# Attention's results turned by VectorE instead of TensorE, with new orders of work, in a macaron block on eight cores

## The diff under test

Where TensorE turned the weighed values, VectorE now does it with its own transpose of a 128 x 512 region, which turns each 32 x 32 square in its place. It reads the accumulation bank and writes `pv_sb`; the denominators and the division read that, and the division writes `o_tok` in an order of columns by squares. A second VectorE transpose, of 128 x 128, gives `oT`. Its rows are then in another order, and the output weights are loaded in four parts that bring their rows into the same one. The instructions and banks of the old turns are gone. Some masks wait for a step of VectorE in addition, and `wo_mean` waits for all four parts of the load. The banks and the order of all engines' lists are new, some steps go from one engine to another, and the numbers of `keep_clock` products differ. The bank tables and parts of the lists are left out of the diff here.

```diff
...
-        s_xdeq = Signal("x_quantised", "GGGGGVGG")
+        s_xdeq = Signal("x_quantised", "GGGGVVGV")
...
-        s_hdiv = Signal("h_divided", "GGGGGGVGVG")
+        s_hdiv = Signal("h_divided", "GGGGVGGGGV")
...
-        s_hdeq = Signal("h_quantised", "GVGVGGGGGV")
+        s_hdeq = Signal("h_quantised", "GVGVGGGGVV")
...
-        s_xrs = Signal("x_scale_back", "GGGGGVGG")
+        s_xrs = Signal("x_scale_back", "G" * 8)
...
-        s_xTe = Signal("xq_evacuated", "AAAAVAAA")
+        s_xTe = Signal("xq_evacuated", "AAAAVVAA")
...
-        s_hTe = Signal("h_evacuated", "AAAAAAAVAA")
+        s_hTe = Signal("h_evacuated", "AAAAAAAVVV")
...
-        s_rot = Signal("rotated", "VGVG")
+        s_rot = Signal("rotated", "VVGV")
...
-        s_qTe = Signal("qT_evacuated", "AVVV")
+        s_qTe = Signal("qT_evacuated", "AVVA")
...
-        s_pve = Signal("pv_evacuated", "V-V-V-A")
-        s_pvT = Signal("pv_transposed", "P-P-P-P")
+        s_pve = Signal("pv_evacuated", "VVVV")
         s_den = Signal("denominators", "VVVV")
         s_odiv = Signal("o_ready", "VVVV")
-        s_oT = Signal("o_transposed", "PPPP")
-        s_oTe = Signal("oT_evacuated", "VAVA")
+        s_oTe = Signal("oT_evacuated", "VVVV")
...
+        weighed = lambda t: cols(pv_sb, t, J * P).rearrange("p (j b c) -> p j b c", j=J, c=ROWS)
+        parted = lambda t: cols(rden, t, H).rearrange("p (j b) -> p j b", j=J).unsqueeze(3)
+        by_square = lambda t: cols(o_tok, t, D).rearrange("p (b j c) -> p j b c", b=P // ROWS, j=J)
         group_probs = lambda m, g: cols(probs, m % RING * G + g, J * P)
         q_parts = lambda t: span(qp, t, H * ROWS).rearrange("p (n s c) -> p n s c", s=PARTS, c=HD)
...
         three_rows = lambda w: bass.AP(w.tensor, w.offset, [[P, P], [STEP_ROWS * P, FC], [1, P]])
+
+        group_rows = lambda g: bass.AP(w_o.tensor, w_o.offset + g * HD * D, [[G * HD * D, J], [D, HD], [1, D]])
         rows_of = lambda buf, n: cols(buf, n, FP).rearrange("p (c k) -> p c k", c=FC)
...
-            sp.dma_start(wo_sb[:, :], w_o).then_inc(l_wo, 16)
+            for g in range(G):
+                sp.dma_start(wo_sb[g * ROWS:(g + 1) * ROWS, :], group_rows(g)).then_inc(l_wo, 16)
...
+            def behind_vector(passed):
+
+                for raised, count in passed:
+                    pool.wait_ge(raised, count)
+
+            def hide_later(n, *passed):
                 t, pair = n // 2, n % 2
                 m = STEPS.index((t, t))
+                behind_vector(passed)
                 pool.wait_ge(*s_exp.done(2 * m + pair))
...
+            root_a(1); rope_sin(2); root_a(2); rope_cos(2); root_a(3); rotate(2); rope_sin(3)
+            hide_later(2, s_klo.done(2)); hide_later(3); rope_cos(3); hide_later(4, s_rot.done(3)); hide_later(5)
+            low_k(3); root_x(4); root_x(5); back_x(4); back_x(5); hide_later(6, s_xdeq.done(5))
+            hide_later(7, s_oTe.done(2)); root_x(6); back_x(6); dequantise(qx, 6); divide_blocks(qh, 5)
+            dequantise(qh, 4); root_x(7); divide_blocks(qh, 6); back_x(7); dequantise(qh, 5); dequantise(qh, 6)
+            divide_blocks(qh, 7); divide_blocks(qh, 8); dequantise(qh, 7)
...
-
             def wo_mean():
-                act.wait_ge(l_wo, 16)
+                act.wait_ge(l_wo, 16 * G)
                 act.activation(wo_scaled[:, :], wo_sb[:, :], ACT.Copy, scale=-1.0 / D,
                                accum_out=wo_less[:, 0:1]).then_inc(s_womean.of(0), 1)
...
             evac_k(1); exp(1); exp(2); exp(3); exp(4); exp(5); exp(6); exp(7); exp(8); exp(9); exp(10); exp(11)
-            evac_o(1); square_x(4); exp(12); magnify(qx, 4); square_x(5); exp(13); magnify(qx, 5); exp(14); exp(15)
-            exp(16); exp(17); exp(18); exp(19); evac_x(5); gate_tanh(4); square_x(6); gate_tanh(5); magnify(qx, 6)
-            load_table(2, ACT.Silu); evac_pv(6); evac_x(6); magnify(qh, 4); evac_o(3); silu(6); square_x(7)
-            magnify(qx, 7); magnify(qh, 5); evac_h(4); evac_x(7); magnify(qh, 6); evac_out(0); silu(7); silu(8)
-            silu(9); evac_h(5); magnify(qh, 7); magnify(qh, 8); evac_h(6); magnify(qh, 9); evac_out(1); evac_out(2)
-            evac_h(8); evac_h(9)
+            square_x(4); square_x(5); evac_q(3); magnify(qx, 4); magnify(qx, 5); exp(12); exp(13); exp(14)
+            gate_tanh(4); exp(15); square_x(6); gate_tanh(5); exp(16); magnify(qx, 6); exp(17); exp(18); exp(19)
+            magnify(qh, 4); evac_x(6); load_table(2, ACT.Silu); silu(6); evac_h(4); square_x(7); magnify(qh, 5)
+            evac_out(0); magnify(qx, 7); magnify(qh, 6); evac_x(7); silu(7); silu(8); silu(9); evac_h(5)
+            magnify(qh, 7); evac_h(6); magnify(qh, 8); magnify(qh, 9); evac_out(1); evac_out(2)
...
-            def evac_pv(n):
-                evac(s_pve, s_pv.done(LAST_STEP[n // 2]), n, pv_cols(cols(pv_sb, n // 2, J * P), n), pv_cols(bank(PV_BANK[n // 2]), n))
-
-            def evac_o(t):
-                evac(s_oTe, s_oT.done(t), t, cols(oT, t, D), bank(O_BANK[t], D))
-
-            def back_x(u):
-
-                dve.wait_ge(*s_rstd.done(u))
-                dve.wait_ge(*s_xscale.done(u))
-                dve.tensor_scalar(cols(xscale_r, u, XB), cols(xscale, u, XB), rstd[:, u:u + 1], None,
-                                  ALU.mult).then_inc(s_xrs.of(u), 1)
+            def turn_pv(t):
+
+                dve.wait_ge(*s_pv.done(LAST_STEP[t]))
+                dve.transpose(cols(pv_sb, t, J * P), bank(PV_BANK[t])).then_inc(s_pve.of(t), 1)
+
+            def turn_o(t):
+
+                dve.wait_ge(*s_odiv.done(t))
+                dve.transpose(cols(oT, t, D), cols(o_tok, t, D)).then_inc(s_oTe.of(t), 1)
...
-            weighed = lambda t: bank(PVT_BANK[t]).rearrange("p (j g c) -> p j g c", j=J, g=G)
-            parted = lambda t: cols(rden, t, H).rearrange("p (j g) -> p j g", j=J).unsqueeze(3)
-
             def denominators(t):
-                dve.wait_ge(*s_pvT.done(2 * t + (t in HALVED)))
+                dve.wait_ge(*s_pve.done(t))
                 dve.reciprocal(parted(t), weighed(t)[:, :, :, HD:HD + 1]).then_inc(s_den.of(t), 1)
             def divide_o(t):
                 dve.wait_ge(*s_den.done(t))
-                dve.tensor_tensor(cols(o_tok, t, D).rearrange("p (j g c) -> p j g c", g=G, j=J), weighed(t)[:, :, :, 0:HD],
-                                  parted(t).to_broadcast([P, J, G, HD]), ALU.mult).then_inc(s_odiv.of(t), 1)
+                dve.tensor_tensor(by_square(t), weighed(t)[:, :, :, 0:HD],
+                                  parted(t).to_broadcast([P, J, P // ROWS, HD]), ALU.mult).then_inc(s_odiv.of(t), 1)
...
-            norm_eps(3); inverse_qk(3); norm_k(3); norm_q(3); evac_pv(2); high_q(3); high_k(3); low_q(3); evac_o(0)
-            denominators(1); divide_o(1); evac_q(3); evac_k(3); block_max(qx, 4, s_exp.done(10)); block_scale(qx, 4)
-            block_inverse(qx, 4); divide_blocks(qx, 4); block_max(qx, 5, s_xdiv.done(4)); block_scale(qx, 5)
-            block_inverse(qx, 5); round_sum(qx, 4); divide_blocks(qx, 5); code(qx, 4); round_sum(qx, 5); code(qx, 5)
-            back_x(5); evac_pv(4); evac_x(4); denominators(2); divide_o(2); dequantise(qx, 5); evac_o(2)
-            block_max(qx, 6); block_scale(qx, 6); block_inverse(qx, 6); gated(4); divide_blocks(qx, 6); hidden(4)
-            round_sum(qx, 6); code(qx, 6); block_max(qh, 4); block_scale(qh, 4); block_inverse(qh, 4); gated(5)
-            hidden(5); denominators(3); divide_o(3); round_sum(qh, 4); block_max(qh, 5); code(qh, 4)
-            block_max(qx, 7, s_silu.done(6)); block_scale(qh, 5); block_scale(qx, 7); block_inverse(qh, 5)
-            block_inverse(qx, 7); hidden(6); divide_blocks(qx, 7); block_max(qh, 6); round_sum(qx, 7)
-            block_scale(qh, 6); code(qx, 7); block_inverse(qh, 6); round_sum(qh, 5); divide_blocks(qh, 6)
-            code(qh, 5); round_sum(qh, 6); hidden(7); code(qh, 6); block_max(qh, 7); hidden(8); block_scale(qh, 7)
-            block_max(qh, 8); block_inverse(qh, 7); block_scale(qh, 8); hidden(9); block_inverse(qh, 8)
-            block_max(qh, 9); divide_blocks(qh, 8); block_scale(qh, 9); block_inverse(qh, 9); round_sum(qh, 7)
-            round_sum(qh, 8); code(qh, 7); code(qh, 8); round_sum(qh, 9); code(qh, 9); dequantise(qh, 9); evac_h(7)
-            evac_out(3)
...
+            root_better(3); root_exact(3); norm_eps(3); inverse_qk(3); norm_q(3); norm_k(3); turn_pv(1)
+            denominators(1); divide_o(0); divide_o(1); turn_o(0); turn_o(1); high_q(3); high_k(3); low_q(3)
+            block_max(qx, 4, s_exp.done(10)); block_max(qx, 5); block_scale(qx, 4); block_scale(qx, 5)
+            block_inverse(qx, 4); block_inverse(qx, 5); evac_k(3); divide_blocks(qx, 4); divide_blocks(qx, 5)
+            round_sum(qx, 4); round_sum(qx, 5); code(qx, 4); code(qx, 5); dequantise(qx, 4); dequantise(qx, 5)
+            evac_x(4); turn_pv(2); denominators(2); divide_o(2); turn_o(2); evac_x(5); gated(4); block_max(qx, 6)
```

(147 more changed lines are left out.)

27 lines of the change are left out of this document (removed).

## The computation

```python
def fp4_quant_dequant(x):      # blocks of 16 along the last dimension
    scale = maximum(max(abs(xb)) / 6.0, 1e-12)
    return GRID[searchsorted(MID, abs(xb / scale))] * sign(xb) * scale

def ffn(x):                    # weights 352 x 128, 352 x 128, 128 x 352
    h = silu(fp4_linear(x, w_gate)) * fp4_linear(x, w_up)
    return fp4_linear(h, w_down)

def attn(x):
    q, k, v = split(x @ w_qkv)           # q: 16 heads of 8; k, v: 4 of 8
    q, k = rope(l2norm(q)), rope(l2norm(k))
    p = softmax(causal(q @ k.T / sqrt(8)))
    return (p @ v) @ w_o

x = x + 0.5 * ffn(layernorm(x))
x = x + attn(layernorm(x))
x = x + 0.5 * ffn(layernorm(x))
```

## Where the time went without the edit

| | us |
|---|---|
| median of 3 runs | 72.54 (72.39 to 72.6) |
| the profiled execution's own time | 72.52 |
| its span on the slowest core | 70.8 (70.5 to 70.8 over the cores) |
| TensorE (PE) busy, 401 matmuls | 62.9 (89%) |
| VectorE (DVE) busy, 224 instructions | 56.1 (79%) |
| ScalarE (ACT) busy, 134 instructions | 54.0 (76%) |
| GpSimd (POOL) busy, 85 instructions | 40.1 (57%) |
| chain that ended last: PE, ACT, DVE, POOL | 54%, 16%, 10%, 10% |

### Profiler output for the unedited kernel

How to read it: one execution, slowest core, us unless ns; L and a number is a source line. 1 busy time by engine, 2 the same in 40 slices (tenths; PEclk the granted TensorE clock), 3 DMA queues, 4 the chain that set the end, 5 groups by cost and what they waited for, 6 DMA issues and landing times.

```text
span 70.8 us, 1429 instructions; the slowest of 8 cores (70.5 to 70.8 us)
## 1 busy us (share of the span) xinstructions
PE 62.9 (89%) x401; PEld 41.1 (58%) x401; DVE 56.1 (79%) x224; ACT 54.0 (76%) x134; POOL 40.1 (57%) x85
## 2 busy tenths in 40 slices
PE   0999978998998999978889999999999999699960
PEld 0969754646776896442552584224452657598850
DVE  0158999999999998989798987574369899989910
ACT  2449868844778998999989999899988835576620
POOL 5706889975785765690997355950014409456600
PEclk9999999999999999999999999999999999999999
DMA  0668100000000000000000000000000000010021
GB/s 0 200 157 193 33 0 0 0 0 5 0 19 0 0 0 0 0 0 0 0 0 0 0 9 5 0 0 0 0 0 0 9 0 0 0 35 2 11 63 37
DMA packets 2535, 1.38 MB, mean 19 GB/s; under 512 B 352, under 2 KB 2528, under 8 KB 2528
## 3 DMA queue, kind: packets, MB, share of 16 engines
q1 hardware_dynamic: 2384, 1.23, 6.8%
q10 hardware_dynamic: 144, 0.07, 0.3%
HBM read 1.03 MB, written 0.26 MB: 18 GB/s over the span
## 4 chain that ended last, share of the span: by engine, by line
PE 54%; ACT 16%; DVE 10%; POOL 10%; issue 5%; POOLq 0%; DVEq 0%
PE psum L991 9%; ACT probs L539 9%; PE psum L933 9%; PE psum L979 4%; PE psum L834 4%; PE psum L887 4%; PE psum L896 4%; PE psum L905 4%; PE psum L941 3%; PE psum L953 2%; POOL rstd L350 2%; DVE psum L580 2%; POOL ha L337 2%; DVE wt L601 1%; DVE wt L606 1%
## 5 line engine op out<-in xcount | busy, mean ns | idle before, releaser
L539 ACT ACTIVATE probs<-psum 128x1024 f32<-128x1024 f32 x20 | 19.2, 1026 | 0.5 <-PE psum L979 0.5
L834 PE MATMUL psum<-ident 128*128 128x128 f32 x46 | 9.7, 335 | 1.9 <-POOL ident L323 1.9
L991 PE MATMUL psum<-probs,v_sb 128*32 128x512 f32 x80 | 10.0, 600 | 0.1
L834 PEld LDWEIGHTS psum<-ident 128*128 128x128 f32 x46 | 8.4, 246 | 2.6 <-POOL ident L323 1.9
L350 POOL TENSOR_TENSOR rstd<-vareps,half 128x1 f32<-128x1 f32 x8 | 4.4, 549 | 7.7 <-ACT square L486 7.7
L402 POOL TENSOR_SCALAR_AFFINE_SELECT probs<-probs 128x1024 f32<-128x1024 f32 x6 | 6.8, 1135 | 2.6 <-ACT probs L539 2.6
L343 POOL TENSOR_TENSOR hq<-ht,hscale 128x352 f32<-128x352 f32 (+1 forms) x7 | 4.7, 678 | 4.6 <-DVE ht L606 4.6
L887 PE MATMUL psum<-wT,xT 128*128 128x352 f32 (+2 forms) x20 | 6.8, 422 | 0.1
L979 PE MATMUL psum<-qT,kT 32*128 32x512 f32 x40 | 5.8, 491 | 1.1 <-DVE qT L617 0.7
L896 PE MATMUL psum<-wT,xT 128*128 128x352 f32 (+2 forms) x20 | 6.7, 415 | 0.1
L337 POOL TENSOR_TENSOR ha<-h,hinv 128x352 f32<-128x352 f32 (+2 forms) x8 | 5.4, 684 | 2.2 <-DVE hinv L590 2.1
(11 more groups left out here) (139 smaller groups left out, 164.5 us busy)
## 6 DMA issues: line engine op xcount, KB each, us to landing
out<-x_out SPq DMA_DIRECT2D x4, 64.0 KB, 1.6
wraw<-in_L_ffn_w_gate SPq DMA_DIRECT2D x1, 192.0 KB, 3.3
wraw<-in_L_ffn_w_up SPq DMA_DIRECT2D x1, 192.0 KB, 3.6
x<-x_in SPq DMA_DIRECT2D x3, 64.0 KB, 4.0
wraw<-in_L_ffn_w_down SPq DMA_DIRECT2D x1, 176.0 KB, 4.2
wqkv_sb<-in_L_attn_w_qkv SPq DMA_DIRECT2D x1, 96.0 KB, 4.0
x<-x_in ACTq DMA_DIRECT2D x1, 64.0 KB, 3.1
wo_sb<-in_L_attn_w_o SPq DMA_DIRECT2D x1, 64.0 KB, 3.4
```

The costliest lines, as they stand in the source:

```text
L539: act.activation(probs[:, at:at + PAIR * J * P], psum[:, first:first + PAIR * 512], ACT.Exp, scale=ATT_SCALE).then_inc(s_exp.of(n), 1)
L834: pe.matmul(bank(place, P), ident[:, :], ident[:, :], start=True, stop=True)
L991: ins = pe.matmul(bank(PV_BANK[t])[g * ROWS:(g + 1) * ROWS, :], cols(v_sb, kt * G + g, ROWS), group_probs(m, g), start=m == FIRST_STEP[t], ...
```

## On the chip

Faster: a run takes 1.7% less time than it did.

The kernel after took 71.41 us (median of 4 runs, 71.30 to 71.52) against 72.57 us before: ratio 0.983, 95% interval 0.980 to 0.987. The spans are 69.4 to 69.6 us. Every median here is that of the fast executions: one of the four of the turns alone, at 77.86 us, was slow and is left out.

What follows compares the result with a forecast made beforehand. The prediction took TensorE to bound the kernel, ScalarE close behind. It summed 1.6 us off TensorE's chain, less about 0.5 us given back, to 1.1 us: 72.5 - 1.1 = 71.4 us, range 70.3 to 72.9 us.

Steps and rivals of the forecast that it cites:

- The sum on TensorE, 1.6 us for what lies in the full stretch: TensorE, nearly always busy from 40 to 50 us: two groups of four turns and about three single turns shorten the end.
- The 2.8 us taken off in all: TensorE's whole loss of twenty turns: 4 x 0.44 us for weighed values plus 4 x 0.26 us for divided output.
- A 32x32 turn costs VectorE what a copy costs: VectorE's turns of weighed values: some 0.7 us each, like the 689 ns copy; small turns about 0.29 us each.
- The rival, twice the copy's price and 73.2 us: VectorE's turns from accumulation banks cost about twice the 0.69 us copy, delaying attention results and quantisation: 73.2 us; slower had 0.19.
- The extra VectorE work is about 2 us: VectorE turns all four weighed values, adds four small turns and takes over two hidden-value evacuations: about 2 us extra.
- VectorE has room, 2.9 us free in ten: From 40 to 50 us VectorE has 2.9 us free, where the extra work of about 2 us falls.
- The masks' new waits are off the path: Masks made to wait for VectorE steps: claimed off the path, with no time term in the sum.
- The load of the output weights in four parts: Loading the output weights in four parts: claimed off the path, with no time term in the sum.
- About 0.5 us given back by VectorE's later steps and the tail: Later VectorE steps and the tail, with two hidden-value evacuations ahead of the last output, return about 0.5 us of TensorE's gain.

Runs made afterwards that it cites:

- the turns alone: Kernel before with VectorE's turns in the old orders, banks and homes of other steps, output weights loaded in four parts: 73.53 us, ratio 1.014.

## Looking back

### Why the prediction was right, and where its reasons were not

The prediction was 71.4 us; 71.41 us was measured, against 72.57 before. The main cause of the gain is TensorE's time freed in the stretch from 37 to 57 us, made usable by the new orders of work. With as many matmul instructions put back on TensorE as the change had taken off (twenty, as ten products nobody reads), the new kernel took 72.98 us, 1.57 us more, and 0.43 us more than the kernel before timed beside it (72.55 us). So the freed time is worth 1.57 us there, and the new orders with VectorE's turns but without the freed time are a loss. The turns without the new orders are a loss too: 73.53 us, 1.0 us slower than before, and 2.1 us slower than with them.

- **The sum on TensorE, 1.6 us for what lies in the full stretch.** Right in size: 1.57 us by the run with the instructions put back; by the timeline TensorE is 1.6 us further in its list at 57 us. That the two agree so closely is in part chance, since the run put back 2.2 us of instructions, some of them ahead of 37 us. The 2.8 us taken off in all was somewhat high: with the turns alone TensorE's busy time fell from 62.9 to 60.5 us, 2.4 us.
- **A 32x32 turn costs VectorE what a copy costs.** Right: 708 ns for 128x512 against 689 ns for the copy, 298 ns for 128x128. The rival, twice the copy's price and 73.2 us, fell by its condition. The Trainium skill, page "VectorE: DVE Perf Modes", section "The three transpose paths", gives VectorE 311 ns for a 128x128 turn in bf16, as 32x32 blocks only; the trace has 298 ns for the same shape in fp32, and no run here turns bf16.
- **The extra VectorE work is about 2 us.** Too high over the whole kernel, where busy time went from 56.1 to 57.3 us, 1.2 us: the sum set nothing against it for two copies of the divided output and one of queries that VectorE gives up. From 37 to 57 us it is 2.1 us (14.73 to 16.87), because more of its other steps lie in that stretch.
- **VectorE has room, 2.9 us free in ten.** This step failed as an argument about where its work stands. The average was true and of no use: with the turns put into the old orders, TensorE's busy time from 37 to 57 us fell from 19.65 to 17.37 us, and all of that became waiting. Two places did it. A division took 0.98 us instead of 0.29 beside a mask; holding that mask back gave 0.50 us (73.53 to 73.03 us). And the last tile's 0.70 us turn, which ScalarE had done as a copy, stood on VectorE ahead of hidden values that GpSimd quantises and TensorE waited for; the timeline puts the remaining 0.48 us there, though no run moved that turn alone. The prediction gave the new orders no term of their own, though the same turns take 73.53 us without them and 71.41 us with them.
- **The masks' new waits are off the path.** Wrong. Without them the kernel took 71.74 us, 0.33 us more. They keep a mask from running beside a division, which took 0.68 us there and 0.29 us behind the waits. The load of the output weights in four parts was off the path as said: nothing waits for it in any of these traces.
- **About 0.5 us given back by VectorE's later steps and the tail.** The two evacuations moved to VectorE at the end cost nothing: given back to ScalarE, the kernel took 71.41 us again, since TensorE's last six products start at 66.4 us either way. What separates the 1.6 us of TensorE's list from the 1.16 us of measured time lies between 57 us and the last output. There TensorE waits 0.82 us for the last unit's quantised values from VectorE (before, 0.64 us for GpSimd's), and their turn starts at 60.36 us instead of 61.24, 0.88 us earlier. Only part is made good behind it, where the last copy comes 1.26 us earlier. The total was right, its place only in part.

So the forecast rested on a right price for the turn and a right size for TensorE's time, but that the sum met the measured time within 0.01 us is luck: the orders had no term, though the 1.1 us depends on them, the masks' waits were taken to do nothing, and the tail's share of the 0.5 us was not there.

Left open: which of the new orders' other steps makes the freed time usable. The new orders with TensorE's own turns were not tried, so it is not shown that the orders alone give nothing; the run with the instructions put back has TensorE's load of that kernel, but VectorE's way of turning. Nor was the load of the output weights in four parts tried alone.

### What to carry to other kernels

Here work moved off the fullest engine paid only once the receiving engine did it at a moment when nobody waited for it, so read the receiver's place in the chain and not its share of busy time. When a step moves its operand from an accumulation bank into SBUF, look at what GpSimd runs beside it, and hold a mask that has time behind the short step that has none. A dose of dummy work measures what freed time is worth, once its instructions have been counted in the trace.

### What the runs showed of the hardware that was not expected

VectorE's division with two SBUF operands did not run beside a GpSimd mask in the two kernels where they met. With VectorE's turns in the old orders, the division of 128x128 took 0.98 us where it started 0.25 us into a mask of 1.09 us, and ended 0.14 us after the mask (41.49 against 41.35 us); with that mask held back it took 0.29 us again. With the new kernel's masks let go it took 0.68 us where it started 0.53 us before the end of a pair of masks, and ended 0.15 us after them (48.47 against 48.32 us). In the kernel before it read the accumulation bank for one operand, and took 0.29 us though it lay inside a mask (41.14 us, in a mask from 40.55 to 41.64):

```profile
41.14 0.29 DVE L781 TENSOR_TENSOR o_tok<-psum,rden 128x128 f32<-128x128 f32 x1
```

```profile
40.55 1.09 POOL L402 TENSOR_SCALAR_AFFINE_SELECT probs<-probs 128x1024 f32<-128x1024 f32 x1
```

The reciprocal, with one SBUF operand, was not held: 0.21 and 0.25 us beside a mask, 0.23 to 0.25 elsewhere. So the change's own move of the division's operand into SBUF made the collision. The Trainium skill, page "SBUF — State Buffer", section "Who interferes with whom", says that a VectorE instruction with two SBUF inputs contends with a GpSimd instruction that reads SBUF, and one with at most one such input, outside the modes that use two ports, does not. By that rule, the traces agree in all three cases: held with two SBUF operands, not held with one of the division's operands in the bank, not held for the reciprocal. The whole wait is not quite added: the division ended 0.14 to 0.15 us after the mask, less than its own 0.29 us.

A product of two 128x128 fp32 operands counts as two matmul instructions in the profile, and a turn of the same size as one: twenty products added took their group from 46 to 86 instructions, and twenty turns dropped took the kernel from 401 to 381. Following closely, both come some 0.11 us apart (four turns hold the chain for 0.44 us in the kernel before, the six instructions of three products for 0.67 us in the kernel with ten products).
